# Two graph layers with routed experts: sixteen half tiles of the second graph product's weights computed during the first product and kept in DRAM

**Profile.** One profiled execution on the slowest core, in us unless ns is written; L12 is line 12 of the kernel. 1 busy time (PEld: TensorE's weight loads), 2 busy tenths in 40 slices (PEclk: granted clock), 3 DMA queues, 4 the chain that ended last, 5 costly groups with the idle time before them and its releaser, 6 DMA issues.

```text
span 979.7 us, 9283 instructions
## 1 busy us (share of the span) xinstructions
PE 734.2 (75%) x2720; PEld 431.6 (44%) x2720; DVE 516.6 (53%) x1030; ACT 496.8 (51%) x481; POOL 377.8 (39%) x311
## 2 busy tenths in 40 slices
PE   6999949999898438899756877788776898268600
PEld 2344425544487427764323323343322587257600
DVE  5300013657464115577979878998977354024312
ACT  0000003477754213379957999999999544123200
POOL 3000001188313774548480001211588015774175
PEclk9999979999899859999969989789799999779955
DMA  9799999358466878849825755457411267468532
GB/s 359 287 422 422 413 287 374 126 201 302 171 182 196 220 194 245 245 167 321 279 88 173 250 171 175 141 173 241 156 35 35 63 200 218 156 174 252 172 99 73
DMA packets 79428, 207.10 MB, mean 211 GB/s; under 512 B 13971, under 2 KB 44434, under 8 KB 64786
## 3 DMA queue, kind: packets, MB, share of 16 engines
q1 hardware_dynamic: 57938, 177.64, 52.9%
q0 software_dynamic: 8192, 16.79, 5.8%
q10 hardware_dynamic: 13248, 12.06, 4.2%
HBM read 177.88 MB, written 33.83 MB: 216 GB/s over the span
## 4 chain that ended last, share of the span: by engine, by line
PE 33%; ACT 17%; DVE 13%; issue 12%; POOL 12%; DMA 9%; SPq 3%; POOLq 1%; ACTq 0%; DVEq 0%
PE bank L1050 21%; POOL AG L432 6%; ACT slot L923 5%; ACT slot L925 5%; POOL xs_d L417 5%; ACT slot L930 5%; DMA wbuf<-wx_d 5%; PE bank L1146 5%; DVE slot L521 3%; PE bank L1156 3%; DVE slot L526 3%; SPq L340 2%; DMA slot<-in_adj_t 1%; PE bank L1134 1%; PE bank L1101 1%
## 5 line engine op out<-in xcount | busy, mean ns | idle before, releaser
L1050 PE MATMUL bank<-slot,XS 128*128 128x512 f32 x1024 | 479.5, 624 | 64.1 <-ACT slot L930 40.5
L1050 PEld LDWEIGHTS bank<-slot,XS 128*128 128x128 f32 x1024 | 199.7, 200 | 319.5 <-issue 244.7
L417 POOL DMA_INDIRECT xs_d<-XNR,sli x128 | 167.6, 1309 | 67.3 <-issue 37.8
L376 POOL TENSOR_TENSOR rs<-ve,nhalf 128x4 f32<-128x4 f32 (+1 forms) x29 | 41.7, 1437 | 380.7 <-DVE ve L477 380.6
L432 POOL DMA_INDIRECT AG<-ys_d,sli x128 | 154.2, 1205 | 69.1 <-issue 37.7
L526 DVE SCALAR_TENSOR_TENSOR slot<-slot 128x2048 f32<-128x2048 f32 x64 | 146.4, 2288 | 38.9 <-ACT slot L925 38.9
L943 ACT ACTIVATE hT<-bank,wbuf 128x256 f32<-128x256 f32 x184 | 77.3, 471 | 171.9 <-PE bank L1146 171.9
L923 ACT ACTIVATE slot<-slot,tiny 128x2048 f32<-128x2048 f32 x64 | 127.5, 1992 | 50.8 <-DVE slot L521 50.8
L521 DVE SCALAR_TENSOR_TENSOR slot<-slot 128x2048 f32<-128x2048 f32 x64 | 146.1, 2282 | 0.0
L930 ACT ACTIVATE slot<-slot,minus 128x2048 f32<-128x2048 f32 x64 | 127.2, 1988 | 2.0 <-DVE slot L526 2.0
L1146 PE MATMUL bank<-xT,wbuf 128*128 128x256 f32 x368 | 106.0, 413 | 29.1 <-DMA wbuf<-wx_d 28.7
(11 more groups left out here) (98 smaller groups left out, 351.6 us busy)
## 6 DMA issues: line engine op xcount, KB each, us to landing
slot<-in_adj_t SPq DMA_DIRECT2D x114, 1024.0 KB, 5.6
wbuf<-wx_d SPq DMA_DIRECT2D x92, 321.0 KB, 3.9
xb<-xs_d ACTq DMA_DIRECT2D x92, 128.0 KB, 3.2
ys_d<-yb SPq DMA_DIRECT2D x92, 128.0 KB, 2.7
xs_d<-hT SPq DMA_DIRECT2D x2, 2816.0 KB, 21.3
xs_d<-XNR,sli POOLq DMA_INDIRECT x128
AG<-ys_d,sli POOLq DMA_INDIRECT x128
out_x<-X SPq DMA_DIRECT2D x8, 256.0 KB, 2.4
```

The lines of the kernel that those rows point to most:

```text
L417: pool.indirect_dma_start(out=xs_d[g % 2], out_offset=bass.IndirectOffsetOnAxis(ap=sli[g][:, k, j:j + 1], axis=0), in_=XNR[:, j, :], in_of ...
L1050: ins = nc.tensor.matmul(bank[:, 4 * (p % 2) + b, :], XS[:, t, :], slots[s][:, b * BK:(b + 1) * BK], start=i == 0, stop=i == T - 1)
```

**Timings so far.**

| | before |
|---|---|
| time, median of 3 runs | 980.2 us (979.77 to 984.84) |
| profiled execution | 981.44 us, span 979.7 us |
| TensorE (PE) busy | 734.2 us, 75% of the span |
| TensorE weight load (PEld) busy | 431.6 us, 44% |
| VectorE (DVE) busy | 516.6 us, 53% |
| ScalarE (ACT) busy | 496.8 us, 51% |
| GpSimd (POOL) busy | 377.8 us, 39% |
| DMA | 207.10 MB, mean 211 GB/s |

**Computes.**

```
x = x + (1/(sum(adj,1) + beta)) * (adj @ ln(x) + beta*ln(x)) @ kernel + bias   # first graph product
x = x + moe_0(ln(x))                       # 8 experts, top 2, 128 -> 256 (gelu) -> 128
weights = where(adj < 1, exp(-2*(1/adj - 1)**2), 0)
x = x + weights @ (ln(x) @ W + B)          # second graph product
x = x + moe_1(ln(x))                       # 8 experts, top 2, 128 -> 256 (relu) -> 128
```

**Patch.** Sixteen half tiles of pass 0 and pass 1 (twelve of `SAVED[0]`, four of `SAVED[1]`) are made into weights during the first product, as the ten kept ones are. Each of the sixteen is then stored from ScalarE's DMA queue into a DRAM buffer, `sens_d`, and its slot is freed when the store has landed. In passes 2 and 3 these sixteen are loaded from the buffer and used without further work; ten come from kept slots, and 38 are made during the second product. Passes 0, 1 and 3 alternate such half tiles with others. Four of the loads are issued between the weight loads of the first experts. The filling of the scatter buffers and the packing of expert weights are issued at later units, and the points at which the second layer's combine, normalise, routing and message steps stand between the half tiles are moved.

```diff
--- before.py
+++ after.py
@@ -29,36 +29,57 @@
     NX, NW, NY = 6, 4, 5
     NS = 14
     KEEP = 10
     HALF = (0, 1, 1, 0)
-    LATE = [12, 13, 14, 15]
-    ORDER = [list(range(T)), [], [], list(range(T))]
-    for i in range(KEEP):
-        ORDER[1] += [HT + i, i]
-    ORDER[1] += list(range(HT + KEEP, T)) + [10, 11] + LATE
-    ORDER[2] = list(range(KEEP)) + LATE + [10, 11] + list(range(HT, T))
+    SAVED = [list(range(HT, HT + 12)), [10, 11, 12, 13]]
+    own0 = list(range(8, HT)) + list(range(T - 4, T))
+    ORDER = [list(range(8)), [], list(range(T)), []]
+    for i in range(12):
+        ORDER[0] += [SAVED[0][i], own0[i]]
+    for i, t in enumerate(SAVED[1] + list(range(KEEP))):
+        ORDER[1] += [t, HT + i]
+    ORDER[1] += [T - 2, T - 1, 14, 15]
+    own3 = list(range(HT)) + list(range(T - 4, T))
+    ORDER[3] = SAVED[0][:4]
+    for i in range(8):
+        ORDER[3] += [own3[i], SAVED[0][4 + i]]
+    ORDER[3] += own3[8:]
     UNITS = [(p, t) for p in range(4) for t in ORDER[p]]
-    kept = [u for u, (p, t) in enumerate(UNITS) if p == 1 and t in ORDER[2][:KEEP + len(LATE)]]
-    kept.sort(key=lambda u: ORDER[2].index(UNITS[u][1]))
-    slot_of, before_of, loads_of = [], [], []
+    kept = [T + ORDER[1].index(t) for t in range(KEEP)]
+    stored_by = {(HALF[p], t): p * T + ORDER[p].index(t) for p in (0, 1) for t in SAVED[p]}
+    fetched = [p >= 2 and (HALF[p], t) in stored_by for p, t in UNITS]
+    EARLY = sorted(list(stored_by.values()) + kept)
+    SENS = EARLY + [u for u in range(2 * T + KEEP, 4 * T) if not fetched[u]]
+    NE = len(EARLY)
+    slot_of, before_of, loads_of, saves_of = [], [], [], {}
     free = [(s, None) for s in range(NS)]
-    loads = [0] * NS
+    storing = []
+    loads, saves = [0] * NS, [0] * NS
     for u, (p, t) in enumerate(UNITS):
-        if p == 2 and u - 2 * T < NS:
+        if p == 2 and u - 2 * T < KEEP:
             s = slot_of[kept[u - 2 * T]]
             before_of.append(None)
         else:
+            while storing and storing[0] + 7 <= u:
+                w = storing.pop(0)
+                free.append((slot_of[w], w))
             s, b = free.pop(0)
             before_of.append(b)
             loads[s] += 1
         slot_of.append(s)
         loads_of.append(loads[s])
-        if u not in kept:
+        if u in stored_by.values():
+            saves[s] += 1
+            saves_of[u] = saves[s]
+            storing.append(u)
+        elif u not in kept:
             free.append((s, u))
     has_diagonal = [p < 2 and t // HT == HALF[p] for p, t in UNITS]
     diag_no = [sum(has_diagonal[:u]) for u in range(len(UNITS))]
-    SENS = kept[:KEEP] + list(range(2 * T + KEEP, 4 * T))
     ctx = ExitStack()
     with ctx:
@@ -143,6 +164,7 @@
         xs_d = [nc.dram_tensor(f"xs_d{i}", (NBLK * SL, D), F32, kind="Internal").ap() for i in range(2)]
         ys_d = [nc.dram_tensor(f"ys_d{i}", (NBLK * SL, D), F32, kind="Internal").ap() for i in range(2)]
         wx_d = [nc.dram_tensor(f"wx_d{i}", (E * P, WROW), F32, kind="Internal").ap() for i in range(2)]
+        sens_d = nc.dram_tensor("sens_d", (len(stored_by) * P, HW), F32, kind="Internal").ap()
         W1d, W2d, b1d, b2d = [w1a, w1b], [w2a, w2b], [b1a, b1b], [b2a, b2b]
         CH = (4, 4, 8, 8, 8)
@@ -151,6 +173,7 @@
         beta_in = sem("beta_in")
         params_in = sem("params_in")
         loaded = [sem(f"loaded{s}") for s in range(NS)]
+        saved = [sem(f"saved{s}") for s in range(NS)]
         consts = sem("consts")
         filled = sem("filled")
         kx_ready = sem("kx_ready")
@@ -217,6 +240,10 @@
         FRONT = {0: 0, 1: 1, 2: 4, 3: 5}
         COMB = {0: 2, 1: 3}
+        def kept_at(u):
+            k = list(stored_by.values()).index(u)
+            return sens_d[k * P:(k + 1) * P, :]
         def batch(kind, q):
             return len(CH) + 4 * kind + q
@@ -275,8 +302,15 @@
             def load_unit(u):
                 p, t = UNITS[u]
                 s = slot_of[u]
-                if before_of[u] is not None:
+                if before_of[u] in saves_of:
+                    sp.wait_ge(saved[s], 16 * saves_of[before_of[u]])
+                elif before_of[u] is not None:
                     sp.wait_ge(prod, before_of[u] + 1)
+                if fetched[u]:
+                    w = stored_by[HALF[p], t]
+                    sp.wait_ge(saved[slot_of[w]], 16 * saves_of[w])
+                    sp.dma_start(slots[s][:, :], kept_at(w)).then_inc(loaded[s], 16)
+                    return
                 sp.dma_start(slots[s][:, :], adj_t[t * P:(t + 1) * P, HALF[p] * HW:(HALF[p] + 1) * HW]).then_inc(loaded[s], 16)
             def pack_weights(L):
@@ -308,6 +342,14 @@
                 sp.dma_start(ys_d[g % 2][b * SL:(b + 1) * SL, :].rearrange("(p s) d -> p s d", p=P),
                              yb[n % NY][:, :, :]).then_inc(y_sent[n % NY], 16)
+            def fill(i):
+                v = xs_d[i].rearrange("(p s) d -> p (s d)", p=P)
+                z = hT[1][:, :, :].rearrange("p c d -> p (c d)")
+                w = NBLK * SL // BK * BK
+                sp.dma_start(v[:, 0:w].rearrange("p (c d) -> p c d", d=BK),
+                             z.unsqueeze(1).to_broadcast([P, w // BK, BK])).then_inc(filled, 16)
+                sp.dma_start(v[:, w:NBLK * SL], z[:, 0:NBLK * SL - w]).then_inc(filled, 16)
             def experts(g):
                 weights_load(g, 0)
                 for b in range(NBLK):
@@ -315,6 +357,8 @@
                         results_store(g, b - NW)
                     if b:
                         weights_load(g, b)
+                    if g == 0 and b in (3, 5, 7, 9):
+                        load_unit(2 * T + KEEP + (b - 3) // 2)
                 for b in range(NBLK - NW, NBLK):
                     results_store(g, b)
@@ -340,19 +384,14 @@
                 sp.dma_start(dst, src).then_inc(params_in, 16)
             for u in range(8, 2 * T):
                 load_unit(u)
-                if u == T + 4:
+                if u in (T + 6, T + 18):
+                    fill((u - T - 6) // 12)
+                if u == T + 12:
                     pack_weights(0)
-                if u in (T + 2, T + 3):
-                    v = xs_d[u - T - 2].rearrange("(p s) d -> p (s d)", p=P)
-                    z = hT[1][:, :, :].rearrange("p c d -> p (c d)")
-                    w = NBLK * SL // BK * BK
-                    sp.dma_start(v[:, 0:w].rearrange("p (c d) -> p c d", d=BK),
-                                 z.unsqueeze(1).to_broadcast([P, w // BK, BK])).then_inc(filled, 16)
-                    sp.dma_start(v[:, w:NBLK * SL], z[:, 0:NBLK * SL - w]).then_inc(filled, 16)
             experts(0)
             pack_weights(1)
             experts(1)
-            for u in range(2 * T + NS, 4 * T):
+            for u in range(2 * T + KEEP + 4, 4 * T):
                 load_unit(u)
             experts(2)
             experts(3)
@@ -511,10 +550,8 @@
             def mask(k):
                 u = SENS[k]
                 s = slot_of[u]
-                if k < KEEP:
+                if k < NE:
                     dve.wait_ge(prod, u + 1)
-                elif k < NS:
-                    dve.wait_ge(prod, kept[k] + 1)
                 else:
                     dve.wait_ge(loaded[s], 16 * loads_of[u])
                 v = slots[s][:, :]
@@ -764,11 +801,11 @@
             nc.vector.tensor_tensor(Kx[:, 0:D], Kx[:, 0:D], Klast, ALU.subtract).then_inc(kx_ready, 1)
             nc.vector.tensor_copy(Kx[:, D:D + 1], ident[:, P - 1:P]).then_inc(kx_ready, 1)
             nc.vector.tensor_tensor(brt[1][:, :], brt[1][:, :], gb_bc[:, :], ALU.add).then_inc(kx_ready, 1)
-            for u in range(8, T + 4):
+            for u in range(8, 2 * T):
                 diagonal(u)
-            evacuate(0)
-            for r in range(T):
-                diagonal(T + 4 + r) if r < T - 4 else None
+                r = u - 4 - T
+                if r == 0:
+                    evacuate(0)
                 if r in (2, 3, 4, 5):
                     add_graph(0, r - 2)
                     front_stats(0, r - 2)
@@ -782,10 +819,12 @@
                 if r == 12:
                     place(0)
                     gates(0)
-                if r >= 9 and r % 2 and (r - 9) // 2 < KEEP:
-                    mask((r - 9) // 2)
-                if r >= 11 and r % 2 and (r - 11) // 2 < KEEP:
-                    squared((r - 11) // 2)
+                if u >= 12 and u - 4 in EARLY:
+                    k = EARLY.index(u - 4)
+                    mask(k)
+                    if k:
+                        squared(k - 1)
+            squared(NE - 1)
             evacuate(1)
             def experts(g, extra):
@@ -830,42 +869,43 @@
             experts(0, beside_front)
             experts(1, beside_combine)
             message_out(0, 2)
-            mask(KEEP)
+            mask(NE)
             combine_stats(0, 3)
-            mask(KEEP + 1)
+            mask(NE + 1)
             offset(COMB[0], 3)
```

(112 more changed lines are left out.)

**Outcome.** Change in run time: +1.5%.

The kernel became slower: 997.59 us median (992.45 to 998.93) against 981.62 us before, measured beside it; ratio 1.0149, 95% interval 1.0101 to 1.0198. The profiled execution has a span of 994.1 us.

What follows compares the result with a forecast made beforehand. ScalarE's weight preparation was taken to bound the second product, with TensorE's work next. The terms 980 - 86 + 10 + 22 + 5 gave 931 us, taken as 928 since sends should quicken when VectorE rests; range 893 to 955 us.

Steps and rivals of the forecast that it cites:

- the row sends: Before the next experts: routing is placed 36 us before the product's end, 32 sends take about 58 us, 22 us show.
- 5 us elsewhere: Four fetched loads between the expert weights and the later fill were taken to add 5 us.
- in the first product ... I count 10 us: First product: ScalarE has room for 94 us more, DMA reaches 258 us in 254; with slots held until stores land, 10 us lost.
- I take 255 us for the stage: Second product: with 38 half tiles left to prepare, the stage takes 255 us, 86 less.
- ScalarE's 94 us: Second product: sixteen half tiles moved out, at 5.89 us each, take 94 us off ScalarE and leave 224 us.
- the slow start: Second product's start: only ten kept and four fetched tiles are ready; the first to prepare needs a slot the product frees.
- TensorE's 238 us at full clock: Second product: TensorE's work comes next after ScalarE's, 238 us at full clock, so the stage can't shrink by 94 us.
- The four loads between the expert weights: Four fetched loads there, together with the later fill, were taken to add 5 us.
- The rival it named: First product: stores and slots choke it, ScalarE and VectorE behind in order, over 90 us, about 990 us; slower given 0.05.

**Why the prediction failed.**

The prediction was that the kernel would take 928 us: 86 us saved in the second product, with 10 us given back in the first product, 22 us by the row sends before the next experts and 5 us elsewhere. It took 997.59 us, 1.5% more than before, outside the range.

**The main cause.** Preparing and storing sixteen half tiles beside the first product made that product 42 us longer than the same order without this work (it ended at 290 us, and at 248 us with the early preparation and the stores both left out), while the second product became only 33 us shorter, and 11.5 us of that were lost again in the wait for the row sends. With the early preparation and the stores left out, and raw half tiles loaded in their place, the kernel took 0.9687 of the time before (0.9658 to 0.9715), and with them it takes 1.0149; that kernel leaves the sixteen half tiles of weights uncomputed, so it measures the price and is no version to use. Against the forecast the larger error is in the second product: the measured change is 63 us above the forecast's sum, of which 53 us are there (33 us saved and not 86) and 24 us in the first product (34 us lost up to the first experts and not 10), while the row sends cost some 10 us less than was taken and the rest 3 us less.

**The step "in the first product ... I count 10 us" failed.** The prediction added up busy time: ScalarE had 183 us free, the DMA engines would go from 213 to 258 busy us in a stage of 254. The busy shares came out about so (ScalarE 163 us, DMA share 0.90 of 285 us), but they don't set the time. The product ended 31 us later than before, and that hides 11 us that the change gained there by other parts, its order and its later filling and packing. Of the cost, the early preparation alone makes 31 us and the stores alone 25; together they make 42. Some 32 of the 42 us are idle time of TensorE and 10 us a lower granted clock: the 597 matmuls recorded up to the product's end were busy 245 us at a mean of 0.93, and 235 us at 0.99 with both left out.

The preparation costs through program order: VectorE's mask waits for TensorE's unit, ScalarE's steps wait for the mask, and the copies and normalise steps that TensorE's transposes need stand behind them, so that TensorE idled 6.7 us at one transpose while the engine it waited for had itself just been waiting 6.7 us. The stores cost through SyncE's queue, which issues all loads: one issue of a fill of the scatter buffers held it for 27.3 us, where it held it for 5.3 us without the stores. The load behind it came late, VectorE waited for the load, and TensorE waited 9.2 us for the graph step that stood behind this wait on VectorE, against 6.1 us without the stores. Loads also waited 55 us in all, nine times, for a store to land and free the slot; how the 25 us divide between the held queue and the held slots was not tried. The Trainium skill, "DMA: Bandwidth & Descriptors", section "Issuing engines are not separate DMA queues", says that transfers started by the scalar and the sync engine run on the same 16 DMA engines and interleave; the trace agrees, as the two fills of 2.8 MB on SyncE's queue landed 25.6 us after issue (median) with the stores on ScalarE's queue and 12.8 us without them. The same section of the Trainium skill says that the time to initiate a transfer is usually small beside the transfer; here one issue took 27.3 of the 36.3 us from its start to the landing, so that the measurement decides.

**The step "I take 255 us for the stage" failed.** The premise was right: before, ScalarE was the bound, and its work fell as reckoned, to 222.7 us for 224 predicted. But the stage took 312 us, and neither ScalarE nor TensorE (256 us busy) filled it. The prediction took off 86 of ScalarE's 94 us, which leaves 8 us for the slow start; its other reason for less than 94, TensorE's 238 us at full clock, did not bind by its own numbers, as 341 less 94 is 247. It overlooked that the change also moved the graph and routing steps of the fourth pass apart. With the half tiles of the second product counted from 0, TensorE's four transposes stand before numbers 35, 38, 41 and 44, and in VectorE's program the normalise steps that feed them stand behind the masks of numbers 46, 50, 53 and 55. That is 11 or 12 half tiles ahead with 14 slots, half of which hold stored half tiles, which need no preparation, where stored and other half tiles alternate; in the kernel before it was 1 ahead. So TensorE waits at a transpose for VectorE, VectorE for a load, the load for a slot, and the slot for TensorE. With the fourth pass's graph and routing steps taken out and done after it, the pass ran in 110 us with no gap, against 153; TensorE's busy time in it fell from 130 to 113 us, as the steps' own matmuls left and the granted clock rose from 0.90 to 1.00, and the rest of the 43 us is idle time. That the distance makes the waits, and not the steps as such, is read from the trace; no run kept the steps and only moved them nearer. The Trainium skill, "Perfetto Trace Analysis", section "Identifying Performance Opportunities", says that the same gap repeating on the engine that should be saturated can mean too little room for the next tile. Here gaps of 6.35 and 8.41 us stood before TensorE's steps within 18 us, and they went with the steps taken out and the same 14 slots, so that the number of slots alone does not make them.

**The slow start was real and has a cause.** No raw half tile lay in a slot when the second product began, so ScalarE could start only 11 us in. With two raw half tiles put in front of stored ones the third pass fell from 159 to 151 us and the kernel from 1.0149 to 1.0055 of the time before. Putting VectorE's steps of that pass back to their old spacing gave no difference clear of the intervals (1.0123). What else keeps the third pass at 150 us, with ScalarE busy 119 of 159, was not taken apart.

**The other terms.** The row sends did show, 11.5 us where 22 were taken: the sends started 39 us before the product's end, near the 36 us that were reckoned, and took 50 us (733.5 to 783.7 us), not 58. They quickened when VectorE rested, as the prediction expected: they took 1.8 to 3.0 us each beside VectorE's work and 0.98 us in its pauses and after its last preparation (ended at 753 us). The four loads between the expert weights cost nothing visible (166.6 and 167.3 us), and the later filling and packing, reckoned as a cost, are among the parts that gained 11 us.

**The rival it named**, a first product choked by stores and slots with ScalarE and VectorE behind in order, was the right one in kind. That its time of 990 us came close is luck: its 90 us put into the forecast's own sum give some 1010 us, 34 us were lost up to the first experts and not 90, and the larger part of the miss, 53 us, came from the second product, which it did not touch.

**What to carry to other kernels.**

Free time on an engine is not room for work if its instructions must wait for another engine: each wait put into an in-order engine delays everything that stands behind it. To place the steps that feed the bottleneck ahead of the waits is the remedy that follows, and was not tried here. When work is taken off the engine that bounds a stage, work out the next bound from the distance between paired steps, counted in buffers: a step on the consumer that needs the producer 11 or 12 units ahead, with fourteen buffers, is a loop. Before storing results early, measure the same order with the work left out; the difference is the true price, here 42 us for 33.

**What had not been expected of the hardware.**

A DMA issue can hold its queue for most of the time until its transfer lands: two issues on SyncE took 27.3 and 16.4 us, and 5.3 and 0.65 us without sixteen 1 MB stores on ScalarE's queue. A full share of the DMA engines does not by itself decide it: the share was 1.01 in the 27.3 us and 0.99 in the 5.3 us, and in the kernel before, without any store, the issue took 18.0 us at 1.01. What does was not found. The sixteen stores themselves landed 9.2 us after issue (median). Loads of half tiles took 7.4 us where they had taken 5.6, but the stores alone do not explain that, since with the early preparation and the stores both left out they took 7.2.
